# Patch rows with a position's four pixels side by side, the half block pooled on TensorE, and the last image's scores and ranks in another order

### Which function is being tuned?

```python
xn = _gn(x)                                     # 32 groups
pooled = xn.reshape(b, c, gh, p, gw, p).mean(axis=(3, 5))
r1 = silu(bn(conv2d(pooled, rw1)))
scores = sigmoid(conv2d(r1, rw2) + rbias2).reshape(b, 576)
top_vals, top_idx = jax.lax.top_k(scores, 144)
y = pixel_unshuffle(sel, 2)                     # sel: the chosen patches of xn
y = silu(bn(conv2d(y, ew1)))                    # 512 -> 64
y = silu(bn(depthwise3x3(y)))
y = bn(conv2d(y, ew2))                          # 64 -> 512
delta[top_idx] = pixel_shuffle(y, 2) * top_vals
out = x + delta
```

### Which lines change?

A patch row goes from (pixel, channel) order to (position, channel, four pixels): the host writes the layout, takes it back from the output, and orders the columns of conv2's weights, scales and biases by it. VectorE's reduce, the group sum of the squares and the expert's turn read by the new order. Blocks 0 to 3 are pooled by VectorE as before; block 4 (64 patches) is pooled by TensorE in 16 accumulating products with the identity, between the last strip sums and the transposes. For the last image, the scores are turned ahead of conv1, VectorE does the ranks ahead of two pending refines, and the find comes ahead of the turn.

```diff
         taps = sb("taps", [C, 2, 2, C])
         s_ones = sb("s_ones", [RB, 32])
         bn = sb("bn", [C, 4])
-        parts = sb("parts", [RB, NRB, C])
+        parts = sb("parts", [RB, NRB - 1, C])
         pooled = sb("pooled", [C, NP])
         squares = [sb(f"squares{s}", [RB, ROW // 2]) for s in range(HALVES)]
         heads = sb("heads", [C, B, HEADS])
...
                                          ACT.Square, bias=neg_shift[0:p, n:n + 1]).then_inc(square_done, 1)
 
             def pooled_sums(n):
+                act.wait_ge(last_pooled, n + 1)
                 act.wait_ge(turned_parts, n + 1)
                 for b, part in enumerate((slice(0, 3 * RB), slice(3 * RB, NP))):
                     done = nc.scalar.activation(pooled[:, part], misc[:, b, 0:part.stop - part.start], ACT.Identity,
...
                 block_in(dve, n, g)
                 if n and g == 0:
                     dve.wait_ge(turned_parts, n)
-                nc.vector.tensor_reduce(parts[0:p, g, :], block(n, g)[0:p, :].rearrange("p (s c) -> p c s", c=C),
-                                        AX.X, ALU.add).then_inc(part_ready, 1)
+                nc.vector.tensor_reduce(parts[0:p, g, :], block(n, g)[0:p, :].rearrange("p (q c r) -> p c q r", q=4, c=C),
+                                        AX.XY, ALU.add).then_inc(part_ready, 1)
 
             def group_squares(n):
                 dve.wait_ge(strip_ps, 2 * NRB * (n + 1))
-                nc.vector.tensor_reduce(strip_sum[:, :], strips[:, :].rearrange("p (x g k) -> p g x k", x=4, k=C // GROUPS),
-                                        AX.XY, ALU.add).then_inc(strips_read, 1)
+                nc.vector.tensor_reduce(strip_sum[:, :], strips[:, :].rearrange("p (g k) -> p g k", g=GROUPS), AX.X,
+                                        ALU.add).then_inc(strips_read, 1)
                 dve.wait_ge(strips_read, n + 1)
                 nc.vector.tensor_copy(group_sq[:, :].rearrange("p (g k) -> p g k", k=C // GROUPS),
                                       strip_sum[:, :].unsqueeze(2).broadcast_to([C, GROUPS, C // GROUPS])).then_inc(group_sq_ready, 1)
...
             nc.vector.tensor_reduce(head_sums[:, :], heads[:, :, :], AX.X, ALU.add).then_inc(head_sums_ready, 1)
             dve.wait_ge(head_sums_ready, 1)
             nc.vector.tensor_scalar(neg_shift[:, :], head_sums[:, :], -1.0 / HEADS, None, ALU.mult).then_inc(shift_set, 1)
-            for g in range(NRB):
+            for g in range(NRB - 1):
                 pool_block(0, g)
             for t in range(B + EXPERT + 2):
                 a, n, r, m = t, t + 1, t - RANKED, t - EXPERT
                 ranks = 0 <= r < B
-                if m > 0:
+                if m > 0 and r != B - 1:
                     refine(m - 1, 1)
                 if a < B:
                     group_squares(a)
...
                 if n < B:
                     pool_block(n, 0)
                     pool_block(n, 1)
+                if r == B - 1:
+                    refine(m - 1, 0)
+                    refine(m - 1, 1)
                 if ranks:
                     indices(r)
                 if n < B:
                     pool_block(n, 2)
                     pool_block(n, 3)
-                    pool_block(n, 4)
-                if 0 <= m <= B:
+                if 0 <= m <= B and a != B - 1:
                     refine(m, 0)
 
         @program.tensor
...
                     done.then_inc(strip_ps, 1)
 
             def turn_parts(n):
-                pe.wait_ge(part_ready, NRB * (n + 1))
-                for g in range(NRB):
-                    p, b = rows_of(g), g // 3
-                    done = nc.tensor.transpose(misc[:, b, RB * (g - 3 * b):RB * (g - 3 * b) + p], parts[0:p, g, :],
-                                               s_at("ident")[0:p, 0:p])
+                pe.wait_ge(part_ready, (NRB - 1) * (n + 1))
+                for g in range(NRB - 1):
+                    b = g // 3
+                    done = nc.tensor.transpose(misc[:, b, RB * (g - 3 * b):RB * (g - 3 * b) + RB], parts[:, g, :], s_at("ident"))
                 done.then_inc(turned_parts, 1)
+
+            def pool_last(n):
+                g = NRB - 1
+                p = rows_of(g)
+                block_in(pe, n, g)
+                v = block(n, g)[0:p, :].rearrange("p (q c r) -> p q r c", q=4, c=C)
+                for s in range(PATCH ** 2):
+                    done = nc.tensor.matmul(misc[:, 1, RB:RB + p], v[:, s // 4, s % 4, :], s_at("ident")[0:p, 0:p],
+                                            start=s == 0, stop=s == PATCH ** 2 - 1)
+                done.then_inc(last_pooled, 1)
 
             def mean(n):
                 pe.wait_ge(sums_ready, n + 1)
...
                     pe.wait_ge(gathered[m], 16)
                 if m:
                     pe.wait_ge(refined, 2 * m - 1 + j)
-                v = sel[m % SELS][:, :].rearrange("s (i j r c) -> s i j r c", i=2, j=2, r=4)
+                v = sel[m % SELS][:, :].rearrange("s (i j c r) -> s i j c r", i=2, j=2, r=4)
                 for i in range(2):
                     for r in range(4):
-                        done = nc.tensor.transpose(pairs[:, j, i, TILE * r:TILE * r + TILE], v[:, i, j, r, :], s_at("ident"))
+                        done = nc.tensor.transpose(pairs[:, j, i, TILE * r:TILE * r + TILE], v[:, i, j, :, r], s_at("ident"))
                 done.then_inc(turned_ps, 1)
 
             def conv1(m):
...
             for g in range(NRB):
                 strip_sums(0, g)
             pe.wait_ge(small_in, 16)
+            pool_last(0)
             turn_parts(0)
             for t in range(B + EXPERT + 1):
                 a, n, r, m = t, t + 1, t - RANKED, t - EXPERT
...
                     strip_sums(n, 0)
                 if a < B:
                     router(a)
+                if r == B - 1:
+                    find(r)
                 if 0 <= m:
                     turn(m, 0)
                     turn(m, 1)
                 if a < B:
                     logits(a)
-                if 0 <= r < B:
+                if 0 <= r < B - 1:
                     find(r)
+                if a == B - 1:
+                    own_scores(a)
                 if n < B:
                     strip_sums(n, 1)
                 if m == 0:
...
                     strip_sums(n, 3)
                 if 0 <= m:
                     conv2(m, 0)
-                if a < B:
+                if a < B - 1:
                     own_scores(a)
                 if 0 <= m:
                     conv2(m, 1)
                 if n < B:
                     strip_sums(n, 4)
+                    pool_last(n)
                     turn_parts(n)
...
     put(small, S_AT["rw1"], np.tile(np.asarray(L0_conv_rw1).reshape(RH, C).T, (1, COPIES)))
     put(small, S_AT["rw2"], np.broadcast_to(np.tile(np.asarray(L0_conv_rw2).reshape(RH, 1), (COPIES, 1)), (C, C)))
 
-    w2 = np.asarray(L0_conv_ew2).reshape(C, 4, HID).transpose(2, 1, 0).reshape(HID, 4 * C)
+    w2 = np.asarray(L0_conv_ew2).reshape(C, 4, HID).transpose(2, 0, 1).reshape(HID, 4 * C)
     put(wide, W_AT["w2"], np.concatenate([w2, w2]))
-    put(wide, W_AT["s2"], np.broadcast_to(np.asarray(L0_conv_eg2).reshape(C, 4).T.reshape(1, 4 * C), (C, 4 * C)))
+    put(wide, W_AT["s2"], np.broadcast_to(np.asarray(L0_conv_eg2).reshape(1, 4 * C), (C, 4 * C)))
     for row in range(2):
-        wide[row:C:HID, W_AT["e2"]] = np.asarray(L0_conv_eb2).reshape(C, 4).T.reshape(1, 4 * C)
+        wide[row:C:HID, W_AT["e2"]] = np.asarray(L0_conv_eb2).reshape(1, 4 * C)
 
     x = np.asarray(x)
-    patches = x.reshape(B, C, GH, 2, 2, GH, 2, 2).transpose(0, 2, 5, 3, 6, 4, 7, 1)
+    patches = x.reshape(B, C, GH, 2, 2, GH, 2, 2).transpose(0, 2, 5, 3, 6, 1, 4, 7)
     heads = np.broadcast_to(x[:, 0:HEADS, 0, 0].reshape(1, B, HEADS), (C, B, HEADS))
     arrays = {"in_patches": np.ascontiguousarray(patches).reshape(B * NP, ROW), "in_heads": np.ascontiguousarray(heads),
               "in_small": small, "in_wide": wide}
...
     args.append(nc.dram_tensor("out_x", (B * NP, ROW), F32, kind="ExternalOutput").ap())
     build(nc, *args)
     r = run_bass_kernel_spmd(nc, [arrays], core_ids=[0])
-    y = r.results[0]["out_x"].reshape(B, GH, GH, 2, 2, 2, 2, C)
-    return np.ascontiguousarray(y.transpose(0, 7, 1, 3, 5, 2, 4, 6)).reshape(B, C, HW, HW)
+    y = r.results[0]["out_x"].reshape(B, GH, GH, 2, 2, C, 2, 2)
+    return np.ascontiguousarray(y.transpose(0, 5, 1, 3, 6, 2, 4, 7)).reshape(B, C, HW, HW)
```

More of the change, by code:

```diff
@@ L144, in build @@
         turned_parts = sem("turned_parts")
+        last_pooled = sem("last_pooled")
         head_sums_ready = sem("head_sums_ready")
```

### What does the profiler show before the change?

The page is one execution under the profiler, slowest core; times in us unless marked ns, Lnnn a source line. Parts: engine busy times, 40 slices in busy tenths (PEclk is TensorE's granted clock), DMA queues, the critical chain, the costliest instruction groups (busy, mean ns, idle before and its releaser), DMA issues.

```text
span 324.2 us, 3188 instructions
## 1 busy us (share of the span) xinstructions
PE 231.0 (71%) x1156; PEld 113.6 (35%) x1156; DVE 235.5 (73%) x347; ACT 161.2 (50%) x197; POOL 68.1 (21%) x78
## 2 busy tenths in 40 slices
PE   0848573786777898589488939893869748876760
PEld 0104113222341454335142613352346445543430
DVE  4992997999799799879999998999870550303320
ACT  4745743555728476556945683677317311223310
POOL 0040000430151052005301520252035044101101
PEclk9985755559555557598958986797767955679996
DMA  7999920299789949953999699689319849833023
GB/s 277 339 411 349 402 94 0 97 346 405 304 294 385 419 195 344 413 248 159 319 403 394 267 338 392 292 334 279 148 39 369 254 193 316 347 136 129 18 113 129
DMA packets 13535, 86.67 MB, mean 267 GB/s; under 512 B 2768, under 2 KB 2896, under 8 KB 3152
## 3 DMA queue, kind: packets, MB, share of 16 engines
q0 software_dynamic: 7840, 47.19, 40.2%
q1 hardware_dynamic: 5680, 39.28, 30.6%
HBM read 48.71 MB, written 47.19 MB: 296 GB/s over the span
## 4 chain that ended last, share of the span: by engine, by line
PE 43%; DVE 30%; ACT 15%; issue 8%; DMA 2%; POOLq 0%; POOL 0%; SPq 0%; DVEq 0%; ACTq 0%
DVE parts L374 17%; PE strips L550 9%; DVE onehot L422 6%; PE finds L605 6%; ACT squares L291 5%; PE pairs L625 5%; PE pairs L646 5%; PE pairs L634 4%; PE pairs L617 3%; PE misc L559 3%; PE pairs L643 2%; PE misc L566 2%; DVE onehot L445 2%; ACT sel_t L317 2%; PE misc L585 2%
## 5 line engine op out<-in xcount | busy, mean ns | idle before, releaser
L374 DVE TENSOR_REDUCE parts<-x 128x128 f32<-128x2048 f32 (+1 forms) x40 | 145.0, 3675 | 3.1 <-DMA x<-in_patches 3.1
L291 ACT ACTIVATE squares<-x,neg_shift 128x1024 f32<-128x1024 f32 (+1 forms) x80 | 87.8, 1143 | 45.1 <-PE strips L550 40.9
L550 PE MATMUL strips<-squares,s_ones 128*32 128x512 f32 (+1 forms) x320 | 80.0, 832 | 16.6 <-ACT squares L291 16.6
L469 DVE SCALAR_TENSOR_TENSOR sel<-pairs,coef,sel 128x1024 f32<-128x1024 f32 x18 | 22.8, 1283 | 51.8 <-PE pairs L646 51.8
L266 POOL DMA_INDIRECT out_x<-x,keep x40 | 39.0, 976 | 40.8 <-DVE keep L433 31.1
L241 POOL TENSOR_TENSOR rstd<-var_eps,minus_half 128x1 f32<-128x1 f32 x8 | 8.0, 1006 | 132.0 <-DVE var_eps L399 132.0
L317 ACT ACTIVATE sel_t<-pairs,shift,rstd 128x1024 f32<-128x1024 f32 (+7 forms) x32 | 24.4, 831 | 19.3 <-PE pairs L617 19.1
L422 DVE SCALAR_TENSOR_TENSOR onehot<-score,small,order 128x576 uint8<-128x576 f32 (+1 forms) x40 | 31.6, 812 | 0.3
L634 PE MATMUL pairs<-h,taps 128*128 128x128 f32 x72 | 15.0, 373 | 22.4 <-ACT h L325 22.4
L550 PEld LDWEIGHTS strips<-squares,s_ones 128*32 128x32 f32 (+1 forms) x320 | 10.9, 123 | 52.5 <-ACT squares L291 38.1
L625 PE MATMUL pairs<-sel_t,small 128*64 128x256 f32 x144 | 24.2, 496 | 5.0 <-ACT sel_t L317 5.0
(11 more groups left out here) (71 smaller groups left out, 190.3 us busy)
## 6 DMA issues: line engine op xcount, KB each, us to landing
x<-in_patches SPq DMA_DIRECT2D x32, 1024.0 KB, 12.2
x<-in_patches SPq DMA_DIRECT2D x8, 512.0 KB, 9.0
sel<-in_wide SPq DMA_DIRECT2D x1, 768.0 KB, 17.6
small<-in_small SPq DMA_DIRECT2D x1, 656.0 KB, 14.4
out_x<-x,keep POOLq DMA_INDIRECT x40, 7.2
sel<-in_patches,index POOLq DMA_INDIRECT x9, 14.2
out_x<-sel,index POOLq DMA_INDIRECT x9, 12.5
heads<-in_heads SPq DMA_DIRECT2D x1, 64.0 KB, 1.8
```

Source lines behind the costliest of these rows:

```text
L291: nc.scalar.activation(squares[h % HALVES][0:p, :], block(n, g)[0:p, ROW // 2 * (h % 2):ROW // 2 * (h % 2) + ROW // 2], ACT.Square, bias=n ...
L374: nc.vector.tensor_reduce(parts[0:p, g, :], block(n, g)[0:p, :].rearrange("p (s c) -> p c s", c=C), AX.X, ALU.add).then_inc(part_ready, 1)
L469: nc.vector.scalar_tensor_tensor(out=v, in0=pairs[:, j], scalar=coef[:, m:m + 1], in1=v, op0=ALU.mult, op1=ALU.add).then_inc(refined, 1)
L550: done = nc.tensor.matmul(strips[32 * x:32 * x + 32, :], s_ones[0:p, :], squares[h % HALVES][0:p, 512 * y:512 * y + 512], start=g == 0, st ...
```

### How fast was the old version?

| what | value |
|---|---|
| time, median of 3 runs | 325.65 us (325.01 to 326.1) |
| the profiled execution | 326.01 us, its span 324.2 us |
| busy: TensorE matmul, VectorE, ScalarE, GpSimd | 231.0, 235.5, 161.2, 68.1 us |
| VectorE, pooling reduces (L374), 40 of them | 145.0 us, 3675 ns each |
| TensorE, strip sums (L550) | 80.0 us |
| transposes of parts begin (images 0 to 7) | 24.5, 52.3, 80.1, 108.3, about 141.5, 171.8, 202.3 and 233.1 us |
| 34.4 to 52.3 us: TensorE, VectorE busy, granted clock | 10.1, 17.9 us, 0.54 |
| 80.1 to 108.3 us | 22.3, 25.9 us, 0.50 |
| 173.0 to 203.6 us | 24.2, 28.7 us, 0.83 |
| 234.0 to 324.2 us (tail) | 59.3, 26.8 us, 0.78 |

### What happened to the run time?

The kernel now needs 14.2% more time.

The changed kernel takes 371.25 us (median of 4 runs, 370.65 to 373.12) against 325.33 us before. The ratio is 1.142, with a 95% interval of 1.137 to 1.148: 14% slower. The profiled execution took 373.12 us, its span is 371.3 us. The experiments further down are compared with seven executions of the kernel before, median 325.65 us, and an execution more than 1.5% above the fastest of its kernel (one of four in each of two experiments) counts in the median but not in the ratio.

The account below looks back on a forecast made before the run. The prediction took TensorE's chain, not VectorE, to end each stage from the third image on. Its terms, +20 for images 3 to 7, -1, +3 and 0 for images 1, 2 and 0, -7 tail, gave +15: 340 us, range 325.5 to 363.

Parts of the forecast that it names:

- That the products stand on the path, and that VectorE does not: From the third image on, TensorE's chain through strip sums and transposes ends a stage; products put between lengthen every stage.
- The price of a product: Priced like a find's ten weight loads (2.39 us high clock, 4.70 low): 16 products 3.8 to 7.5 us.
- a way to about 360 us: Patch rows make TensorE's weight loads read every fourth element; if that halves their rate, a stage pays 7 us.
- The first three images: Products fill TensorE's waits for parts in images 0, 1 and 2: 0, -1 and +3 us.
- The tail: Last scores turned about 9 us earlier, find near 256.3 us instead of 263.96, part of the low clock gone: -7 us.
- The way to a faster kernel that the forecast named: Added products keep TensorE at the high clock, saving some 14 us: about 321 us; chance of faster 0.16.

### Why the forecast of 340 us fell short of 371 us

**Main cause.** The kernel is 46 us slower because TensorE now pools the half block (64 patches) of each image in 16 fp32 products that stand on the chain of waits of every image. They take 7.7 us an image, 61.8 us in all. With the half block back on VectorE, and all else of the change in place, the kernel takes 313.0 us, 58 us less than the changed one and 4% less than the kernel before.

**That the products stand on the path, and that VectorE does not: right.** For images 3 to 7 (counted from 0) the forecast had VectorE waiting for TensorE, so that a lighter VectorE would buy nothing. With all five blocks pooled by VectorE in the new layout, in five reduces of 2.27 us instead of 3.67 us, VectorE's work in a later stage fell from 28.7 to 21.7 us, and the stage stayed at 30.6 us.

**The price of a product: the step that failed.** The forecast took a product to cost what one of the ten weight loads of a find costs, 3.8 us for all 16 at the high clock and 7.5 us at the low one, and charged about 4 us to each of the five later stages, 20 us. They took 7.7 us, and the stages grew by 5.7, 6.1, 10.7, 10.5 and 10.3 us, 43 us. Three things are in this.

- The weight loads read every fourth element of the new rows. A recorded piece, of which a product has two, then takes 0.241 us at either clock level. With the products reading neighbouring elements instead (and so adding up other values) it took 0.118 us at the high clock and 0.221 us at the low one, and the kernel 356.4 us, so this is worth 15 us. The forecast named it as a way to about 360 us and left it out of the sum; its own terms with 7 us in each of the five stages give 356 us, not 360. The Trainium skill, "Advanced Engine Details and Errata", section "Memory Cachelines", says that SBUF wants at least two hits on a 16-byte line and that an access to a new line each time is penalised; four floats are such a line, and the pair of runs agrees with it at the high clock; at the low clock the difference is small.
- The low clock under the products. With neighbouring elements, where the pace follows the clock, the products of images 1 to 3 took 7.1 us each and those of images 4, 6 and 7 3.8 us. So even without the slow loads the high-clock price would have been too low for these three stages, and that kernel is still 16 us above the forecast.
- The low clock behind the products. In a late stage it falls about 3.6 us after they begin and stays at 0.50 for some 17 us, until the next turn is over; in the kernel before it was low there for some 3 us and high again for the turn. Turn and conv1 of the next tile take 3.65 and 3.59 us, against 1.94 and 1.95 us. A late stage is about 10.4 us longer, 7.7 us of it the products; the 2.7 us that are left fit this, but no run held the clock high to price it. With neighbouring elements the clock fell at this place too, so the slow loads are not the cause of the fall; but the low stretch was then some 10 us and the turn took 2.2 to 3.1 us, so part of its length goes with them.

**The first three images: wrong by 12 us.** The forecast let the products fill the time in which TensorE had waited for VectorE: 0, -1 and +3 us. Measured were +3.9, +3.5 and +6.6 us. The waits were filled, but they were 4.05, 5.37 and 1.61 us and the products 7.7 us; the difference, 3.7, 2.3 and 6.1 us, is close to what was measured. The way of counting was right and the price again too low: the kernel before had the low clock in the stage of image 1 (0.54 granted), where the forecast's own 7.5 us for that clock gives +2.1 us and not -1, and in the stage of image 3 (0.50), which was charged 4 us all the same.

**The tail: right in direction, too small.** The forecast was -7 us; the tail became 10.2 us shorter. The new order of the last image's scores, ranks and find alone, put into the kernel before, was worth about 5 us. The rest goes with the clock: the first tail tile's depthwise and the find and turn behind it took 1.16, 2.66 and 2.20 us in the changed kernel, and 2.08, 4.70 and 3.45 us in the kernel with the half block on VectorE, which has the same order and a tail of 87.4 us against 81.0 us. What sets the clock's phase there was not tried.

**The way to a faster kernel that the forecast named** was that added products would hold the clock high. It went the other way: 0.73 over the products of a late stage and 0.50 behind them, and issuing each twice, with neighbouring elements, took 10.6 to 13.9 us for 64 pieces where the high clock would give 7.6.

The sum with measured sizes: +14.0 for images 0 to 2, +43.3 for images 3 to 7, -10.2 for the tail, 47.1 us between the two profiled spans of 324.2 and 371.3 us.

### What carries over to other kernels?

Before work is moved off an engine that is nearly always busy, look at who waits for whom at the end of the stage: here VectorE was 94% busy in a late stage and still waited for TensorE, and nearly every microsecond given to TensorE behind its last strip sums was one of the kernel (54 us more of products made it 55 us longer). In each late stage TensorE waits 4.2 us for ScalarE ahead of the depthwise; whether products issued there would cost less was not tried. A layout that makes one engine's reads contiguous makes another's strided, so price both sides: the same rows took a reduce from 3.67 to 2.27 us and a weight load from 0.12 to 0.24 us. And a change of three parts should be timed in parts: two of them were worth 4% together, and the third lost 58 us.

### What did the runs show of the hardware that was not expected?

- The product's piece that reads every fourth float keeps one pace, 0.241 us, at granted clock 1.00 and 0.50. A transpose that reads every fourth float hardly suffers: 16 of them took 2.16 us at the high clock in a middle stage against 1.94 us with neighbouring elements, and 2.33 against 2.19 us in the tail. Why the two differ was not tested; each fp32 product stands in the trace as two pieces, and each transpose as one.
- Half the partitions do not make a load cheaper in these rows: 0.118 us a piece with 64 partitions, and 0.10 to 0.12 us in the finds of the middle stages (1.99 to 2.39 us for 20), whose loads mostly have 128. The Trainium skill, "TensorE: Matmul & The Clock Gate", section "LDWEIGHTS (loading the stationary operand)", says that the columns count and not the partitions; these rows agree.
- TensorE without a gap is no guarantee of the high clock: under products issued back to back, TensorE's busy share 1.00, the granted clock went from 1.00 (182.5 to 185.0 us) to 0.50 (185.5 to 194.0 us).
- VectorE's reduce over 2048 elements went from 3675 to 2270 ns when the inner run became four neighbouring floats instead of one float in every 128.
